# The first tile's layer norm on ScalarE, and one-head sums signalled per half of the columns

### Which function is being tuned?

```python
def _layernorm(x, axis=-1, eps=1e-05):
    m = jnp.mean(x, axis=axis, keepdims=True)
    v = jnp.var(x, axis=axis, keepdims=True)
    return (x - m) / jnp.sqrt(v + eps)
...
        h = (x @ W).reshape(n, heads, out_c)
        ...
        e = jax.nn.leaky_relu(al_s[src] + al_d[dst], NEG_SLOPE)
        m = jax.ops.segment_max(e, dst, num_segments=n)
        ex = jnp.exp(e - m[dst])
        z = jax.ops.segment_sum(ex, dst, num_segments=n)
        alpha = ex / (z[dst] + 1e-16)
        msg = h[src] * alpha[:, :, None]
        out = jax.ops.segment_sum(msg, dst, num_segments=n)
        ...
        return out + bias
...
    h = jnp.maximum(_layernorm(x, axis=-1), 0.0)
    x = x + _L0_gnn_ref(h, ...)
    h = jnp.maximum(_layernorm(x, axis=-1), 0.0)
    x = x + _L1_gnn_ref(h, ...)
    h = jnp.maximum(_layernorm(x, axis=-1), 0.0)
    x = x + _L2_gnn_ref(h, ...)
    h = jnp.maximum(_layernorm(x, axis=-1), 0.0)
    x = x + _L3_gnn_ref(h, ...)
```

### What was edited?

In the norms of layers 1 to 3, tile 0 is normalised by ScalarE in two passes, first x - mean (Identity with a bias), then times 1/std (Copy with a scale); VectorE gives it -mean and 1/std (`ln_scale`) between its work on tile 1. VectorE goes on normalising tile 1. The one-head sums go through the halves in the order 1, 0, and `fin_mm` is signalled after each half; VectorE takes each half's division, add and statistics as it comes (the weights' sum stands in half 1). The row bias of layers 1 and 2 is added to x in `attention_1`, before the wait for the transposed weights, instead of in `finish`.

```diff
--- before.py
+++ after.py
@@ -124,6 +124,7 @@
         rstd = alloc(ctx, "rstd", [P, NT])
         identity = eye[:, 0, 0:P]
         warm = alloc(ctx, "warm", [P, 2])
+        nmean = alloc(ctx, "nmean", [P, 1])
         wa = alloc(ctx, "wa", [P, KT, 4 * H1], F32R)
 
 
@@ -240,7 +241,7 @@
 
         sems = {}
         for name in """warm_ready ld_x ld_eye ld_const ld_sel ld_edge ld_q ld_bcol ld_bg qg_sum w_hi w_lo w_used chain achain pchain
-                ln_var ln_std ln_h lnT lnH lnL edges_ready oh_ready src_ready oh_used counts_mm cr_ready cnt_ready nat_mm
+                ln_var ln_std ln_h ln_h0 ln_rstd lnT lnH lnL edges_ready oh_ready src_ready oh_used counts_mm cr_ready cnt_ready nat_mm
                 ones_ready colsum_mm cntT_mm mask_ready deg_ready sdeg cn_ready qT_ready qg_hi qg_lo tmp_step
                 rel_hi rel_lo root_mm root_sum root_relu root_h h2_lo hg_hi hg_lo sel_ready lhs_q lhs_c0 lhs_c1 lhs_in lhs_in1 z_ready sig_ready mul_ready fold_ready red_done acc_copied qi_mm
                 qi_ready qi_hi qi_lo blend_ready th_ready alpha_ready hn_ready hn_hi hn_lo hnT x_res x_ready arow1_in arow2_in brow_in
@@ -435,7 +436,10 @@
                     keep_warm(W_LN if k > 1 else 13, 5 if k < 3 else 3)
                 dst = banks(0, 3).rearrange("p (k n) -> p k n", k=KT)
                 for t in range(NT):
-                    pe.wait_ge(S("ln_h"), 2 * k + t + 1)
+                    if k and t == 0:
+                        pe.wait_ge(S("ln_h0"), k)
+                    else:
+                        pe.wait_ge(S("ln_h"), k + 2 if k else t + 1)
                     for kt in range(KT):
                         m = pe.transpose(dst[:, kt, t * P:(t + 1) * P], src[:, t, kt * P:(kt + 1) * P], identity)
                         if t == 1 and kt % 2:
@@ -831,14 +835,14 @@
                 exp_transposes(n, 0, tr)
                 pe.wait_ge(S("gh_hi"), (6, 17)[a // 2])
                 for dt in range(NT):
-                    for fc in range(2):
+                    for fc in (1, 0):
                         w = 384 + 2 * fc
                         for st in range(NT):
-                            if dt == 0 and fc == 0:
+                            if dt == 0 and fc == 1:
                                 pe.wait_ge(S("pT_ready"), H1 + 2 * (a // 2) + st + 1)
                             m = pe.matmul(ps[:, fin + 2 * dt + fc, 0:w], pT[:, 0, st, dt * P:(dt + 1) * P],
                                           hN[:, st, fc * 384:fc * 384 + w], start=st == 0, stop=st == NT - 1)
-                    m.then_inc(S("fin_mm"), 1)
+                        m.then_inc(S("fin_mm"), 1)
 
 
             def heads_4(order):
@@ -959,6 +963,13 @@
                 for t in range(NT):
                     act.wait_ge(S("ln_var"), 2 * k + t + 1)
                     act.sqrt(std[:, t:t + 1], var[:, t:t + 1]).then_inc(S("ln_std"), 1)
+                    if k and t == 0:
+                        act.wait_ge(S("ln_rstd"), k)
+                        act.activation(hnat1[:, 0, :], x[:, 0, :], ACT.Identity, bias=nmean[:, 0:1])\
+                           .then_inc(S("achain"), 1)
+                        tables[0] += 1
+                        act.wait_ge(S("achain"), tables[0])
+                        act.activation(hnat1[:, 0, :], hnat1[:, 0, :], ACT.Copy, scale=rstd[:, 0:1]).then_inc(S("ln_h0"), 1)
 
             def ln_relu(k):
                 for j in range(3):
@@ -1241,7 +1252,7 @@
             attention_1(1)
 
             table(ACT.Sqrt)
-            act.wait_ge(S("fin_mm"), 2)
+            act.wait_ge(S("fin_mm"), 4)
             load_att1(ins["att21"])
             load_att2(ins["att22"])
             ln(2)
@@ -1341,6 +1352,13 @@
                 link(dve.reciprocal(rstd[:, t:t + 1], std[:, t:t + 1]))
                 dve.tensor_scalar(dst[:, t, :], src[:, t, :], mv[:, t, 0:1], rstd[:, t:t + 1],
                                   ALU.subtract, ALU.mult).then_inc(S("ln_h"), 1)
+
+            def ln_scale(k):
+
+
+                dve.wait_ge(S("ln_std"), 2 * k + 1)
+                dve.tensor_scalar(nmean[:], mv[:, 0, 0:1], -1.0, None, ALU.mult)
+                dve.reciprocal(rstd[:, 0:1], std[:, 0:1]).then_inc(S("ln_rstd"), 1)
 
             def ln_lo(k):
                 for j in range(3):
@@ -1593,6 +1611,8 @@
                 x2 = x[:, t, :].rearrange("p (f w) -> p f w", f=2)
                 dve.tensor_tensor(x2, x2, ps[:, hn_bank(t):hn_bank(t) + 2, 0:384], ALU.add).then_inc(S("x_ready"), 1)
                 dve.wait_ge(S("x_ready"), t + 1)
+                if t:
+                    ln_scale(1)
                 ln_stats(1, t, x)
 
             tiles = [3]
@@ -1786,6 +1806,8 @@
                 maxima_N(0, 4 + k, row, msk)
                 lrelu_N(0, 0, 4 + k, row, r02[:, 0, 0, :])
                 terms_N(0, 1)
+                dve.wait_ge(S("brow_in"), 16 * (k + 1))
+                link(dve.tensor_tensor(x[:], x[:], brow[:].unsqueeze(1).broadcast_to([P, NT, D]), ALU.add))
                 dve.wait_ge(S("pT_mm"), H1 + k + 1)
                 for st in range(NT):
                     dve.scalar_tensor_tensor(pT[:, 0, st, :], ps[:, tr, st * N:(st + 1) * N], 1.0, c[:, st, :],
@@ -1797,24 +1819,30 @@
 
             def finish(k):
 
-                dve.wait_ge(S("brow_in"), 16 * (k + 1))
-                link(dve.tensor_tensor(x[:], x[:], brow[:].unsqueeze(1).broadcast_to([P, NT, D]), ALU.add))
                 b0 = (0, 4)[k]
                 for dt in range(NT):
-                    dve.wait_ge(S("fin_mm"), 2 * k + dt + 1)
-                    link(dve.tensor_scalar(zr[:, dt:dt + 1], ps[:, b0 + 2 * dt + 1, 384:385], EPS_SM, None, ALU.add))
-                    link(dve.reciprocal(zr[:, dt:dt + 1], zr[:, dt:dt + 1]))
-                    for fc in range(2):
+                    for i, fc in enumerate((1, 0)):
                         cs = slice(fc * 384, fc * 384 + 384)
+                        dve.wait_ge(S("fin_mm"), 4 * k + 2 * dt + i + 1)
+                        if i == 0:
+                            link(dve.tensor_scalar(zr[:, dt:dt + 1], ps[:, b0 + 2 * dt + 1, 384:385], EPS_SM, None, ALU.add))
+                            link(dve.reciprocal(zr[:, dt:dt + 1], zr[:, dt:dt + 1]))
                         m = dve.scalar_tensor_tensor(x[:, dt, cs], ps[:, b0 + 2 * dt + fc, 0:384], zr[:, dt:dt + 1],
                                                      x[:, dt, cs], ALU.mult, ALU.add)
-                    m.then_inc(S("lay_half"), 1)
-                    dve.wait_ge(S("lay_half"), 2 * k + dt + 1)
-                    ln_stats(k + 2, dt, x)
-
-
-            for t in range(NT):
-                ln_norm(1, t, x, hnat1)
+                        if i:
+                            m.then_inc(S("lay_half"), 1)
+                            dve.wait_ge(S("lay_half"), 2 * k + dt + 1)
+                        else:
+                            link(m)
+                        if dt and i:
+                            ln_scale(k + 2)
+                        m = dve.bn_stats(stat[:, dt, fc, :], x[:, dt, cs])
+                    link(m)
+                    link(dve.bn_aggr(mv[:, dt, :], stat[:, dt, :, :]))
+                    dve.tensor_scalar(var[:, dt:dt + 1], mv[:, dt, 1:2], EPS_LN, None, ALU.add).then_inc(S("ln_var"), 1)
+
+
+            ln_norm(1, 1, x, hnat1)
             ln_lo(1)
             dve.wait_ge(S("mask_ready"), 2)
             dve.wait_ge(S("b1row_in"), 16)
@@ -1831,8 +1859,7 @@
             attention_1(1, 0, cnt)
             finish(0)
 
-            for t in range(NT):
-                ln_norm(2, t, x, hnat1)
+            ln_norm(2, 1, x, hnat1)
             ln_lo(2)
             dve.wait_ge(S("arow1_in"), 16)
             heads_4("T0 T1 G0 M0 L0 C0 T2 P0 T3 G1 M1 L1 C1 T4 P1 T5 G2 g0 g1 l0 l1 M2 L2 C2 T6 P2 T7 G3 g2 g3 l2 l3 "
@@ -1843,8 +1870,7 @@
             attention_1(3, 1, f(cntS))
             finish(1)
 
-            for t in range(NT):
-                ln_norm(3, t, x, hnat1)
+            ln_norm(3, 1, x, hnat1)
             ln_lo(3)
             dve.wait_ge(S("brow_in"), 16 * 3)
             link(dve.tensor_tensor(x[:], x[:], brow[:].unsqueeze(1).broadcast_to([P, NT, D]), ALU.add))
@@ -1856,7 +1882,7 @@
                                          ALU.mult, ALU.subtract).then_inc(S("gh_lo"), 1)
             for n in range(4):
                 t, cs, _, src = gcn_piece(n)
-                dve.wait_ge(S("fin_mm"), 4 + n + 1)
+                dve.wait_ge(S("fin_mm"), 8 + n + 1)
                 dve.scalar_tensor_tensor(x[:, t, cs], src, dinv[:, t:t + 1], x[:, t, cs],
                                          ALU.mult, ALU.add).then_inc(S("lay_half"), 1)
```

### What did one profiled run look like?

How to read it: one execution, slowest core, us unless ns; L and a number is a source line. 1 busy time by engine, 2 the same in 40 slices (tenths; PEclk the granted TensorE clock), 3 DMA queues, 4 the chain that set the end, 5 groups by cost and what they waited for, 6 DMA issues and landing times.

```text
span 729.9 us, 12513 instructions
## 1 busy us (share of the span) xinstructions
PE 682.2 (93%) x4259; PEld 569.8 (78%) x4265; DVE 508.0 (70%) x1055; ACT 442.5 (61%) x603; POOL 479.5 (66%) x381
## 2 busy tenths in 40 slices
PE   6999999989999999999989999999798989989988
PEld 3658889967777779889967777779777967878967
DVE  6983254569999982495569999982567665895273
ACT  3972354679888864744678888864464434646421
POOL 0002696599999996897598999996706426664820
PEclk9999999999999999999999999999999999999999
DMA  8141265252311405576252321123623244423101
GB/s 338 47 131 44 86 216 173 66 152 54 77 44 43 131 1 177 211 273 205 66 139 59 80 50 43 43 83 135 224 78 130 86 194 143 146 89 130 44 22 44
DMA packets 20610, 82.14 MB, mean 113 GB/s; under 512 B 3665, under 2 KB 4305, under 8 KB 20305
## 3 DMA queue, kind: packets, MB, share of 16 engines
q1 hardware_dynamic: 19984, 77.82, 33.2%
q10 hardware_dynamic: 576, 3.67, 1.3%
HBM read 68.11 MB, written 0.79 MB: 94 GB/s over the span
## 4 chain that ended last, share of the span: by engine, by line
PE 61%; DVE 18%; POOL 6%; ACT 5%; issue 5%; DMA 2%; SPq 1%; DVEq 1%; POOLq 0%; ACTq 0%
PE ps L325 11%; PE ps L326 10%; PE ps L327 10%; PE ps L624 9%; PE ps L641 7%; DVE prod L1538 6%; POOL wL L1281 5%; PE ps L517 2%; PE ps L605 2%; ACT ps L1070 2%; DMA lhs<-qgL 2%; PE ps L447 2%; ACT wH L946 1%; PE ps L651 1%; PE ps L518 1%
## 5 line engine op out<-in xcount | busy, mean ns | idle before, releaser
L1281 POOL TENSOR_TENSOR wL<-wraw,wH 128x512 fp32r<-128x512 f32 x201 | 260.2, 1330 | 209.3 <-ACT wH L946 172.5
L1538 DVE TENSOR_TENSOR prod<-ps,qT 128x1024 f32<-128x1024 f32 x192 | 223.2, 1216 | 9.6 <-PE ps L641 6.7
L1297 POOL TENSOR_TENSOR fold<-prod 128x512 f32<-128x512 f32 x176 | 219.2, 1281 | 14.9 <-PE ps L641 14.9
L1070 ACT ACTIVATE ps<-ps 128x1024 f32<-128x1024 f32 x192 | 192.1, 1011 | 29.2 <-PE ps L624 25.5
L624 PE MATMUL ps<-sel,lhs 128*128 128x512 f32 x384 | 138.3, 443 | 17.1 <-DVE prod L1538 11.9
L946 ACT CAST wH<-wraw 128x1536 fp32r<-128x1536 f32 x70 | 103.5, 1479 | 51.9 <-PE ps L327 51.5
L641 PE MATMUL ps<-eye,fold 128*128 128x128 f32 x704 | 107.8, 276 | 1.3 <-POOL fold L1297 1.0
L641 PEld LDWEIGHTS ps<-eye,fold 128*128 128x128 f32 x704 | 88.4, 147 | 19.0 <-issue 1.9
L624 PEld LDWEIGHTS ps<-sel,lhs 128*128 128x128 f32 x384 | 58.3, 190 | 37.6 <-DVE prod L1538 28.8
L325 PE MATMUL ps<-wH,hTH 128*128 128x512 f32 (+1 forms) x216 | 80.7, 374 | 2.5 <-DVE hTL L1349 2.1
L326 PE MATMUL ps<-wL,hTH 128*128 128x512 f32 (+1 forms) x216 | 79.7, 369 | 0.0
(11 more groups left out here) (215 smaller groups left out, 1329.2 us busy)
## 6 DMA issues: line engine op xcount, KB each, us to landing
wraw<-in_weights SPq DMA_DIRECT2D x70, 768.0 KB, 4.5
lhs<-qgH SPq DMA_DIRECT2D x32, 96.0 KB, 2.9
lhs<-qgL SPq DMA_DIRECT2D x32, 96.0 KB, 2.4
lhs<-hgH SPq DMA_DIRECT2D x14, 192.0 KB, 2.7
lhs<-hgL SPq DMA_DIRECT2D x14, 192.0 KB, 3.2
arow<-in_att ACTq DMA_DIRECT2D x1, 2048.0 KB, 9.2
qT<-in_qT SPq DMA_DIRECT2D x1, 1536.0 KB, 8.3
w1slot<-in_w1n SPq DMA_DIRECT2D x4, 384.0 KB, 5.4
```

The lines of the kernel that those rows point to most:

```text
L1070: act.activation(z, z, ACT.Sigmoid).then_inc(S("sig_ready"), 1)
L1281: m = pool.tensor_tensor(wL[:, i % SPL, cs], wraw[:, i % RAW, cs], f(wH[:, i % SPL, cs]), ALU.subtract)
L1297: pool.tensor_tensor(fold[:, k % FR, :], src[:, 0:CH // 2], src[:, CH // 2:CH], ALU.add)\
L1538: dve.tensor_tensor(prod[:, k % PR, :].rearrange("p (l n) -> p l n", n=NB), banks(2 * (k % ZR), 2).rearrange("p (l n) -> p l n", n=NB), q. ...
```

### How long did it take before?

| | us |
|---|---|
| median of 3 runs | 735.14 |
| lowest, highest | 730.64, 736.46 |
| profiled execution, its own time | 731.68 |
| profiled execution, span of the trace | 729.9 |
| TensorE busy in the span | 682.2 (93%) |
| VectorE busy | 508.0 (70%) |
| ScalarE busy | 442.5 (61%) |
| GpSimd busy | 479.5 (66%) |

### What happened to the run time?

Change in run time: +0.28%.

| | before | changed |
|---|---|---|
| median, us | 732.86 (21 runs) | 734.64 (21 runs) |
| lowest to highest, us | 729.98 to 736.46 | 733.38 to 737.41 |
| ratio to the kernel before | | 1.0028, 95% interval 1.0015 to 1.0042 |
| profiled execution, span, us | 731.68, 729.9 | 734.16, 732.3 |

The changed kernel is 0.28% slower, 1.8 us in the medians, and clear of the noise. The profile's hand-overs (from the first product of a layer's sums to the first product of the next layer) do what the change meant. Here is the timeline of the end of layer 2 and of the norm behind it in the changed kernel, to be read against the earlier trace rows; the columns are the same.

The account below looks back on a forecast made before the run. The prediction took a serial hand-over (TensorE sums, VectorE adds and normalises, TensorE transposes) to bound the kernel where the change acts. Gains of 0.4 + 0.4 less 0.1, about 0.7 us, gave 734.2 us, range 730.4 to 736.9.

Parts of the forecast that it names:

- Sum: 0.4 + 0.4 - 0.1, about 0.7 us: Norms before layers 1 to 3: 0.4 us won before each of layers 2 and 3, 0.1 us lost before layer 1.
- within 1%: Whole kernel: the changed time stays within 1% of the time before, chance 0.91.
- The row bias: VectorE ahead of the weighting: the 1.75 us add fits the 2.41 us gap, delays nothing and allows the signal per half.
- The halves: One-head sums: first half lands about 1.2 us before 701.39, so VectorE's last variance comes about 0.7 us earlier.
- The norm: ScalarE's two passes, about 0.8 us each, delay tile 1's root; its transposes start near 708.6 instead of 708.97, 0.35-0.4 us won.
- the loss of about 0.1 us: Norm before layer 1, with no such sums before it: ScalarE's passes delay the second root, costing about 0.1 us.
- The way to slower: ScalarE's Identity pass might need another function table: two 1.28 us loads per norm, about 742 us; slower by over 1%: 0.05.

### Why was the prediction wrong?

**The main cause.** The prediction summed the gains and losses of three hand-overs (each from the first product of a layer's sums to the first product of the next layer) and took the rest of the kernel to stay as it was. It didn't: the change allocates a tile of one column for -mean in the middle of the allocations, which moves every tile behind it by 32 bytes, and TensorE's products in layer 0, which read those tiles, ran slower with no instruction of theirs changed (233 instead of 229 ns from start to start on one group, 37.5 instead of 36.8 us for it). In two stretches of layer 0 that is 1.6 us. The kernel before with this tile alone, used by nothing, took 735.75 us, a ratio of 1.0030 (1.0014 to 1.0047) where the whole change has 1.0028. TensorE's clock falls from 2.4 to 1.2 GHz for 3.4 us a few times in each run, and a fit over 195 runs puts 1.3 us on each fall. The change with -mean in a spare column of an existing tile, so that all addresses stay, ran 2.2 ± 0.8 us faster than the change itself at equally many falls (734.00 against 736.21 us in the medians). Adding the shift alone brings the loss and taking it away alone removes it, so this is shown; why these addresses are slower for TensorE is not.

**The step that failed** is the line "Sum: 0.4 + 0.4 - 0.1, about 0.7 us": a term was missing, that of the addresses, of 1.6 us in the traces and 2.3 ± 0.6 us in the timed runs, larger than all that were in it. The range of 730.4 to 736.9 held the 734.64 us, and "within 1%" was right, but that was the width of the range and not the reasoning: a gain of 0.7 us was forecast and a loss of 1.8 us came.

**The row bias.** Said to fit in VectorE's gap of 2.41 us and to delay nothing: right but for a hair. With the add in it 0.82 us of the gap are left; the weighting came 0.07 us later behind the transposes.

**The halves.** Said to bring the last variance about 0.7 us forward: right in kind, and mis-sized downward. VectorE took the first half 1.57 instead of 2.93 us behind the first product, and the last variance's operation started 7.74 instead of 8.72 us behind it, 1.0 us earlier (1.1 with the halves and the early bias alone). With these two alone the hand-over fell from 12.45 to 11.91 us.

**The norm.** Two passes at about 0.8 us were forecast; they took 0.94. The prediction said that the second root would queue behind them and that the warming products would cap the gain; both show in the trace (the variance is there at 709.27, the root starts at 710.23; TensorE's transposes start only at 710.53, when the loads of the warming products are through). The Trainium skill ("ScalarE: Activation LUTs", section "What ACT_TABLE_LOAD costs") gives about 280 ns + 0.833 ns for each column for a pass with a pointer as its bias. An estimate from that page's figures is 920 ns for 768 columns; the traced 937 ns agrees within 2%. What the prediction didn't ask is whether the passes give anything beside the halves: they don't. With the norm on ScalarE as the only change each hand-over became 0.14 us longer, and with the halves the hand-over was 11.95 us with the passes and 11.91 to 11.92 without them. In layer 1 the loss of about 0.1 us came as forecast (tile 1's transposes 6.55 us behind the add to x, 6.42 before).

**The change's own worth.** The hand-over went from 12.45 to 11.95 us, less 0.07 for the weighting, in each of two layers; with the loss of 0.1 in layer 1 taken off, that is about 0.75 us by the traces, against 0.7 forecast. At the old addresses the timed runs give -0.6 ± 0.7 us, which agrees and doesn't exclude nothing at all. This part of the sum was right in size, with some luck: the prediction reckoned the gain with ScalarE's passes in it, and they gave none; the halves and the early bias brought all of it. With the halves and the early bias alone, at the old addresses, the kernel took 733.66 us and came to -1.3 ± 0.7 us at equal falls.

**The way to slower.** Another function table for Identity was named, at 742 us (six loads of 1.28 us are 7.7 us, where it said some 7). It didn't happen: there are seven table loads before and after. The Trainium skill (same page, section "Table sets: the hidden batching unit") says that identity and copy are in every set, and the trace agrees for the set of the square root: no load came between the root and either pass. The prediction's bad case was looked for in the instructions and lay in the layout.

**The clock.** The changed trace has one fall of TensorE's clock more than that of before, and it cost 1.4 us at the sixteen products behind a gap (3.32 instead of 1.93 us). It was tempting as the cause, since it lies where the times part most. But a second trace of the changed kernel has no fall behind the same gap, while its runs were still slower (736.21 us, ratio 1.0047); and with warming products in that gap its trace has none either, and it stayed at a ratio of 1.0017 (1.0002 to 1.0033), 1.6 ± 0.6 us above before at equal falls. The kernel with the unused tile had as many falls as the one before (3.6 and 3.5 on average) and was slower all the same. So the falls aren't the main cause. They may be a second one: the kernels with the halved signal had 3.8 to 4.4 falls on two chips where the kernel before had 2.8 and 3.1, and as many as it on a third. On the chip with three such kernels the difference is 1.3 ± 0.5 falls, and on the third it is 0.0 ± 0.5. At 1.3 us each that is 1 to 2 us on the two chips, enough to hide the change's gain: with the tile behind all others the ratio was 1.0008 (0.9989 to 1.0027), and with the column 1.0019 (0.9998 to 1.0040). The repeat of the change itself was 3.6 us above before in the means: 1.5 ± 0.7 us remain at equal falls, and the rest goes with 1.6 falls more. How the 1.8 us of the first comparison divide is open, as the falls of the kernel before are not on record there. Whether the earlier hand-over brings more falls stays open too, since the chips disagree.

### What carries over to other kernels?

A new tile in the middle of the allocations is a change to every instruction that reads what lies behind it: put small additions at the end, or in a column that an existing tile's rounding leaves free (here each small tile takes 32 bytes, so a third column moved nothing), and time the allocation alone when a small change disappoints. Lay the two traces side by side by TensorE's instructions before believing a cause: here a step was a wait or a fall of the clock, and a steady creep in untouched code was the layout. A fall of the clock in one trace is no property of the kernel until a second trace has it. The signal per half paid, because the consumer waited for the producer's first results; moving half a norm to an idle engine that needs two passes in a row did not.

### What did the runs show of the hardware?

- Products of 128x512 that read tiles moved by 32 bytes followed each other at 233 ns on average instead of 229; moved by 64 bytes it was 227 ns for this group, but the stretch from 271 to 351 us (products on qiH and h2H among others) took 0.56 us more. The Trainium skill ("SBUF — State Buffer", section "Operand start alignment") asks only that a 4-byte operand starts at a multiple of 4, which all of these do; that is a rule for what is allowed, and the runs show that the time differs within it: the kernel with the unused tile has a ratio of 1.0030.
- TensorE's clock fell from 2.4 to 1.2 GHz for 3.4 us behind idle gaps of 1.55 to 2.6 us in one execution and not behind the same gap in another: behind the gap of 1.72 us in layer 1 it fell in two traces of ten. Seven of the eleven traces have a fall near 540 us with no gap over 0.4 us in the 6 us before it, and four have one of 6.8 us near 530. Executions of one kernel had one to six falls, at about 1.3 us each in the total, and this makes most of the spread from 730 to 737 us.
